# Five score masks of a banded attention kernel: 256 of 384 columns written into PSUM by ScalarE ahead of the half, 128 left to TensorE

## The chip, the core and the metric

The kernel runs on one core of a Trainium2 chip. The metric is the device time of one execution in microseconds (us); the median of three runs is given. TensorE is called PE, VectorE DVE, ScalarE ACT, GpSimd POOL and SyncE SP, as in the profile. PE's matmuls and its loads of weights have rows of their own (PE and PEld). A later version counts as faster or slower when its time differs from this one's.

## The reference

A tower over 32 sequences of 256 tokens with 192 features. Four token layers come first, then one causal attention layer and a routed feed-forward layer with 16 experts. The token layer is the part that matters here:

```
for l in range(4):
    q, k, v = heads(h @ Wq[l] + bq[l]), heads(h @ Wk[l] + bk[l]), heads(h @ Wv[l] + bv[l])   # 12 heads of 16
    a = band_attention(q, k, v, mask)      # |i - j| <= 64, softmax over allowed keys
    h = layer_norm(h + a @ Wo[l] + bo[l], ln1_s[l], ln1_b[l])
    f = gelu(h @ W1[l] + b1[l])            # 192 -> 768
    h = layer_norm(h + f @ W2[l] + b2[l], ln2_s[l], ln2_b[l])
```

The scores that the band excludes are set to a large negative number before the softmax.

## The kernel before, in words

**Work and stages.** A turn is one sequence in one layer, so there are 32 x 4 = 128 turns of the token stage. Two sequences are in flight side by side, s = 0 and s = 1, each with its own four PSUM banks (`bank[s][0..3]`, 512 f32 columns each). The program runs in halves; in each half every engine works on up to five turns that stand at different stages: G (transposes of the hidden state, q and k), V (v, and the stacking of q and k), F (row-wise scores, for the row maxima), K (key-wise scores, exponentials, products with v, output projection, first layer norm) and B (feed-forward, second layer norm). In one half F and B have the same s as G, and V and K have the other; in the next half the roles swap, V becomes F and F becomes K. The first four halves have no B. The order on each engine is written out by hand in `tensor_token`, `scalar_token`, `vector_token`, `pool_token` and, for the queue of SP, `half`. Semaphores keep the engines in step: `ph.wait` waits for a count, `ph.inc` raises one when the instruction is done.

**The scores.** Both kinds of scores are kept as 384 columns: 192 keys for each of two blocks of 128 queries, or the reverse. A mask goes into the bank first and two bf16 matmuls of 192 columns add to it. `pe_scores` runs over 14 steps: step i has the key-wise scores of head i of turn K (`pe_scores2`) and the row-wise scores of head i - 2 of turn F (`pe_scores1`). So PE begins with the keys of heads 0 and 1, the rows of head 0, the keys of head 2, the rows of head 1, the keys of head 3, and so on; behind steps 6, 10 and 13 stand products with v (`pe_products`). The mask is written by PE itself, as a matmul of the unit matrix with the mask (`pe_mask`, L382): `maskb` for rows, `mseq` for keys (the latter is made by POOL for each sequence in `pool_masks`, L1150 and L1152, semaphore "ms"). For the keys of heads 7, 8, 9 and 11 ACT writes all 384 columns instead, from inside its own loop of exponentials (L664, semaphore "wm"), and PE only adds.

**Who waits for whom in the loop.** The keys' scores use three banks in turn (`keys_bank`), so from head 3 on PE waits for the exponential (L661, semaphore "p") that reads head h - 3. The rows' scores use four banks and wait from head 4 on for the row maxima of DVE (L885, semaphore "mx"), which take two heads at a time. Before the first keys' scores of a half PE also needs the turn's maxima, which SP brings into `qkT` by two transfers (L1203, L1206, semaphore "mT"). SP issues its transfers in order: the store of a finished turn (L1411), the residual (L1389), the transposes of the stack (L1400), the next hidden state (L1361) and the maxima.

**ACT's order in a half.** Twelve exponentials with the copy of the transposed h1 (L680) behind the second, the copies of outputs, hidden state, v, q and k, then a table load for Gelu, six gelus of 256 columns (L717, semaphore "g"), and a dummy activation (`table`, L695) that brings the Exp table back. The gelus read the six banks that `up_bank` names:

```
return (bank[s][0], bank[s][3], bank[1 - s][2], bank[s][1], bank[s][2], bank[1 - s][3])[f][:, 0:S]
```

Of these, banks 0, 1 and 3 of s take the next half's keys of heads 0, 1 and 2, and banks 2 and 3 of 1 - s take the next half's rows of heads 0 and 1. The matmuls that fill them (`pe_up`, L512 and L515) write columns 0 to 255. On PE the order behind those is the down projection of the first three slices (L526), the transposes of h1 (L483, L484), the other three slices, and then the next half's scores.

The causal stage later in the program (`scalar_causal`, `tensor_causal`) uses the same helpers with other masks: its `pe_mask` adds 256 columns in one matmul, and its products have 128 and 256 columns.

Of the kernel before, what the change touches and what calls it, by code (L numbers as in the profile page):

```python
# [33 lines left out]
T = S // P  # L34
FF = 768
FC = FF // P
# [19 lines left out]
SCOLS = 384  # L56
# [6 lines left out]
MASK_LINKS = 1  # L63
# [18 lines left out]
PROD = (6, 10, 13)  # L82
WRITTEN = {6: (7, 8, 9), 10: (11,)}
WRITTEN_HEADS = (7, 8, 9, 11)
LEAD = 2


# [126 lines left out]
def tower(nc, a, hbuf, am_d, xs, sd, out, B, L, V):  # L214
# [4 lines left out]
    with ExitStack() as ctx:  # L219
# [6 lines left out]
        bank = [[banks[s][:, i, :] for i in range(4)] for s in ST]  # L226
# [14 lines left out]
        eyeb = sb("eyeb", [P, P], BF16)  # L241
        maskf = sb("maskf", [P, 4, SCOLS], F32)
        maskb = sb("maskb", [P, 4, SCOLS], BF16)
# [11 lines left out]
        qk = sbs("qk", [P, T, 2, NH, DH], F32)  # L255
# [14 lines left out]
        mseq = sbs("mseq", [P, SCOLS], BF16)  # L270
# [46 lines left out]
        common = dict(  # L317
            h_in=16, r_in=16, hT_ps=1, hT=1, qk_ps=2, v_ps=1, qk=2, v=1, stk=1, xp=32,
            qh=2, sc1=NH, mx=NH // 2, m=1, mr=16, mT=16, sc2=NH, p=NH, pv=NH, ot=1, otT_ps=2, att=1,
            aT_ps=1, aT=1, wo_ps=1, var1=1, rstd1=1, h1=1, h1T_ps=1, h1T=1)  # L320
        ctx.callback(sem.close)
        layer_sems = Semaphores(nc)
        tok = Phase(layer_sems, dict(
            common, tb=2, am_in=16, ms=1, wm=len(WRITTEN_HEADS), ml=MASK_LINKS, hb2=1, w1_ps=FC, g=FC, w2_ps=1, r2=1, var2=1, rstd2=1, h2=1,
            h_st=16, sl=TOK_STACK_LINKS, fl=MAX_LINKS, bl=TOK_BACK_LINKS, b2=FFN_LINKS), "t",
            ("h1", "h1T", "r2", "h_st", "xp", "tb"))
        em = Phase(layer_sems, dict(el=EMBED_LINKS, var=1, rstd=1), "e", ())
# [12 lines left out]
        def pe_hidden_T(ph, pe, G, F, causal):  # L340

            s = G.s
            if F:
                ph.wait(pe, "mx", F.s, F.it, 5)
            if not causal:
                ph.wait(pe, "h_in", s, G.it)
            elif not (isinstance(G.it, int) and G.it == 0):
                ph.wait(pe, "x0", s, G.it - 1)
            ph.inc(pe_transposes((h1 if causal else hcur)[s], bank[s][2]), "hT_ps", s)
# [26 lines left out]
        def pe_mask(ph, dst, mask):  # L376


            part = lambda x: x[:, 0:SCOLS]
            if ph is not tok:  # L380
                part = lambda x: x[:, 0:SCOLS].rearrange("p (x c) -> p x c", c=P)[:, 0:3:2, :]
            nc.tensor.matmul(part(dst), eyeb[:], part(mask), start=True, stop=ph is not tok)  # L382

        def pe_scores1(ph, pe, F, K, h, masks, qcols, causal):

            s = F.s
            if h == 0:
                ph.wait(pe, "xp", s, F.it)
            if h == 0:
                ph.wait(pe, "v", s, F.it)  # L390
            if h == 2 and K:
                ph.wait(pe, "y" if causal else "r2", K.s, K.it, 0)
            if h == 3:
                ph.wait(pe, "h1T", s, F.it, 0)
            if h >= 4 and h % 2 == 0:
                ph.wait(pe, "mx", s, F.it, h // 2 - 1)
            dst = bank[s][(h + 2) % 4]
            pe_mask(ph, dst, maskb[:, masks, :])
            for t, (c0, f0, w) in enumerate(qcols):
                last = nc.tensor.matmul(dst[:, c0:c0 + w], qT[s][:, h, t * P:(t + 1) * P],  # L400
                                        kT[s][:, h, f0:f0 + w], start=False,
                                        stop=(t == T - 1), skip_group_check=ph is not tok)
            ph.inc(last, "sc1", s)

        def keys_bank(ph, s, h):
            return bank[s][(0, 1, 3)[h % 3]]

        def pe_scores2(ph, pe, K, V, h, kcols):


            s = K.s
            written = ph is tok and h in WRITTEN_HEADS
            if h == 2 and ph is not tok:
                ph.wait(pe, "sT", s, K.it, 0)
            if h == 1 and V:
                ph.wait(pe, "qk", V.s, V.it)
            if h == 0:
                ph.wait(pe, "mT", s, K.it)
            if h == 0 and ph is tok:
                ph.wait(pe, "ms", s, K.it)  # L420
            dst = keys_bank(ph, s, h)
            if written:
                ph.wait(pe, "wm", s, K.it, WRITTEN_HEADS.index(h) + 1)
            elif h >= 3:
                ph.wait(pe, "p", s, K.it, h - 2)
            if not written:
                pe_mask(ph, dst, mseq[s] if ph is tok else maskb[:, 3, :])
            for t, (c0, f0, w) in enumerate(kcols):
                last = nc.tensor.matmul(dst[:, c0:c0 + w], kT[s][:, h, t * P:(t + 1) * P],  # L429
                                        qT[s][:, h, f0:f0 + w], start=False,  # L430
                                        stop=(t == T - 1), skip_group_check=ph is not tok or written)
            ph.inc(last, "sc2", s)

        def pe_products(ph, pe, K, g, kcols):
# [52 lines left out]
        def up_bank(s, f):  # L487

            return (bank[s][0], bank[s][3], bank[1 - s][2], bank[s][1], bank[s][2], bank[1 - s][3])[f][:, 0:S]
# [29 lines left out]
        def pe_down(ph, pe, B, slices):  # L519


            s = B.s
            for f in slices:
                ph.wait(pe, "g", s, B.it, f + 1)
                for t in range(T):
                    last = nc.tensor.matmul(bank[1 - s][0][:, t * D:(t + 1) * D],  # L526
                                            flat_pT(s)[:, f * S + t * P:f * S + (t + 1) * P], w2[:, f, :],
                                            start=(f == 0 and t == 0), stop=(f == FC - 1), skip_group_check=True)
            if f == FC - 1:
                ph.inc(last, "w2_ps", s)  # L530
# [31 lines left out]
        def pe_scores(ph, pe, V, F, K):  # L562
            causal = ph is not tok
            qcols, kcols, masks = (CAUSAL_Q, CAUSAL_K, 2) if causal else (BAND_COLS, BAND_COLS, 0)
            for i in range(NH + LEAD):
                if F and i >= LEAD:
                    pe_scores1(ph, pe, F, K, i - LEAD, masks, qcols, causal)
                if K and i < NH:
                    pe_scores2(ph, pe, K, V, i, kcols)
                if K and i in PROD:  # L570
                    pe_products(ph, pe, K, PROD.index(i), kcols)

        def tensor_token(ph, pe, G, V, F, K, B):

            pe_scores(ph, pe, V, F, K)
            if G:
                pe_hidden_T(ph, pe, G, F, False)
            if V:
                pe_v(ph, pe, V)
            if K:  # L580
                pe_output(ph, pe, K)
            if G:
                pe_qk(ph, pe, G, F)
            if K:
                pe_att_T(ph, pe, K)
            if B:
                pe_up(ph, pe, B, G, F, UP_BEGIN)
            if K:
                pe_project(ph, pe, K)
            if B:  # L590
                pe_up(ph, pe, B, G, F, UP_REST)
            if B and V:
                ph.wait(pe, "v", V.s, V.it)
            if B:
                pe_down(ph, pe, B, range(0, NPAIR))
            if K:
                pe_h1_T(ph, pe, K, h1)
            if B:
                pe_down(ph, pe, B, range(NPAIR, FC))

        def tensor_causal(ph, pe, G, V, F, K, B):

# [90 lines left out]
        def table(ph, B, k, func):  # L693

            ph.inc(nc.scalar.activation(spare[B.s][:, k:k + 1], zero[:], func), "tb", B.s)  # L695

        def scalar_token(ph, act, G, V, F, K, B):
            if K:
                act_probabilities(ph, act, K, B)
            elif B:  # L700
                act_h1(ph, act, B)
            if G:
                act_hidden(ph, act, G)
            if V:
                act_v(ph, act, V, K, False)
            if G:
                act_top(ph, act, G)
            if K:
                act_att(ph, act, K)
            if B:  # L710
                s = B.s
                ph.wait(act, "tb", s, B.it, 0)
                table(ph, B, 0, ACT.Gelu)
                act.wait_ge(w_ffn, B.wf)
                for f in range(FC):
                    ph.wait(act, "w1_ps", s, B.it, f + 1)
                    ph.inc(nc.scalar.activation(flat_pT(s)[:, f * S:(f + 1) * S],  # L717
                                                up_bank(s, f), ACT.Gelu, bias=b1[:, f:f + 1]), "g", s)
                table(ph, B, 1, ACT.Exp)

        def scalar_causal(ph, act, G, V, F, K, B):
# [617 lines left out]
        with nc.Block() as block:  # L1339
# [232 lines left out]
            common, tb=2, x0=1, var0=1, rstd0=1, lg_ps=1, ex=1, sig=1, sh_ps=FC, sg=3, sh=3, sT_ps=1, sT=1,  # L1572
# [588 lines left out]
```

How the kernel before makes its waits and increments, by code:

```python
def wait_apart(eng, sem, value, held, held_value):  # L139
    eng.lower_val(value)
    eng.wait_ge(held, held_value)
    eng.wait_ge(sem, value)
# [37 lines left out]
    def wait(self, eng, key, s, it, k=None):  # L184
        assert k != 0 or key in self.lifted, key
        eng.wait_ge(self.sem[key][s], self.value(key, it, k))
# [163 lines left out]
        def pe_qk(ph, pe, G, F):  # L351
            s = G.s
            ph.wait(pe, "hT", s, G.it)
            if F:
                ph.wait(pe, "mx", F.s, F.it)
            if G.wqk is not None:
                pe.wait_ge(w_qk, G.wqk)
            for t in range(T):
                for c in range(2):
                    last = nc.tensor.matmul(bank[s][1 + t][:, 0:2 * D], hTa[s][rows_of(c), c, t * P:(t + 1) * P],
                                            wqk[rows_of(c), c, :], start=(c == 0), stop=(c == 1))
                ph.inc(last, "qk_ps", s)
# [1 line left out]
        def pe_v(ph, pe, V):  # L364
            s = V.s
            dst = bank[s][0]
            if V.wv is not None:
                pe.wait_ge(w_v, V.wv)
            for t in range(T):
                for c in range(2):
                    last = nc.tensor.matmul(dst[:, t * D:(t + 1) * D], hTa[s][rows_of(c), c, t * P:(t + 1) * P],
                                            wv[rows_of(c), c, :], start=(c == 0), stop=(c == 1))
            ph.inc(last, "v_ps", s)
# [92 lines left out]
        def pe_project(ph, pe, K):  # L467
# [1 line left out]
            ph.wait(pe, "aT", s, K.it)  # L469
            if K.wb is not None:
                pe.wait_ge(w_back, K.wb)
            for t in range(T):
```

## Time and profile before

| what | value |
|---|---|
| median of three runs | 5204.06 us (5203.84 to 5209.34) |
| span of the profiled execution | 5197.8 us |
| outside the span, by the median | 6.3 us |
| PE busy | 4916.7 us, 95% |
| DVE busy | 3497.7 us, 67% |
| ACT busy | 2695.5 us, 52% |
| POOL busy | 1162.8 us, 22% |
| mean granted TensorE clock | 0.978 |

The span runs from the first to the last instruction of one execution under the profiler; no other time of that execution is given, so the median of the runs stands beside it. The busy shares are means over the whole program, whose stages differ: the token stage with its 128 turns fills the first two thirds of the span, the causal stage and the routing follow, and the experts are last.

### The profile page before, as it was taken

To read this page: it belongs to the slowest core of one execution; us is meant where nothing else is said; L and a number is where in the kernel's file an instruction comes from. 1 tells how busy PE (TensorE), PEld (TensorE's weight loads), DVE (VectorE), ACT (ScalarE), POOL (GpSimd) and SP (SyncE) were. 2 spreads that over 40 slices of the span, in tenths; PEclk is the share of its full clock that TensorE was granted. 3 is DMA by queue.
4 is the path that set the end of the run, shared out by engine and by line. 5 is a ranking of instruction groups with operands and counts; after the bars stand their busy time and mean duration, and the time that the engine had idled before them with its cause. 6 is when DMAs were issued, how large, how long until landed. Compare 5 with 4: busy or idle time off the path is not lost. (4 is left out here: it accounts for less than half of the span.)

```text
span 5197.8 us, 118240 instructions
## 1 busy us (share of the span) xinstructions
PE 4916.7 (95%) x41336; PEld 3812.0 (73%) x41336; DVE 3497.7 (67%) x9027; ACT 2695.5 (52%) x5640; POOL 1162.8 (22%) x1094
## 2 busy tenths in 40 slices
PE   5999999999999999999999999979999964999998
PEld 4888888788888788888788888757777742666656
DVE  7888877677777677777677777578888855443432
ACT  2666666666666566666666666535555530111111
POOL 3333321111111111111111111100000001545453
PEclk8999999999999999999999999989999986999999
DMA  6555554444444444444544444344444420333232
GB/s 133 109 109 109 109 108 102 104 95 96 98 95 101 104 97 96 97 96 94 112 96 95 94 94 94 71 98 100 98 103 104 98 79 18 75 83 91 67 92 44
DMA packets 1258683, 488.27 MB, mean 94 GB/s; under 512 B 1062275, under 2 KB 1245216, under 8 KB 1258560
## 3 DMA queue, kind: packets, MB, share of 16 engines
q1 hardware_dynamic: 1230816, 449.78, 39.4%
q0 software_dynamic: 27744, 36.92, 4.3%
q8 instruction: 69, 1.13, 0.1%
q14 instruction: 54, 0.44, 0.0%
HBM read 162.17 MB, written 60.28 MB: 43 GB/s over the span
## 5 line engine op out<-in xcount | busy, mean ns | idle before, releaser
L661 ACT ACTIVATE pT<-banks 128x384 f32<-128x384 f32 x1920 | 874.5, 494 | 512.9 <-PE banks L429 508.7
L885 DVE TENSOR_REDUCE mx<-banks 128x4 f32<-128x768 f32 x768 | 719.4, 950 | 247.8 <-PE banks L400 247.8
L1142 POOL TENSOR_TENSOR rstd<-ve,half 128x2 f32<-128x2 f32 x288 | 215.9, 750 | 2677.3 <-DVE ve L791 2677.3
L382 PE MATMUL banks<-maskb,eyeb 128*128 128x384 bf16 (+1 forms) x2304 | 724.0, 314 | 61.4 <-DMA qkT<-stack 22.5
L400 PE MATMUL banks<-qkT 128*128 128x192 bf16 (+2 forms) x3840 | 635.2, 248 | 0.0
L429 PE MATMUL banks<-qkT 128*128 128x192 bf16 (+2 forms) x3840 | 631.5, 247 | 0.6 <-ACT banks L664 0.5
L526 PE MATMUL banks<-w,pT 128*128 128x192 f32 x3072 | 554.5, 330 | 0.0
L526 PEld LDWEIGHTS banks<-w,pT 128*128 128x128 f32 x3072 | 492.7, 190 | 42.4 <-issue 21.9
L512 PE MATMUL banks<-nT,w 128*128 128x256 f32 x1920 | 472.6, 382 | 7.0 <-DMA b<-in_b 3.1
L400 PEld LDWEIGHTS banks<-qkT 128*128 128x128 bf16 x3840 | 379.4, 99 | 107.3 <-issue 2.5
L717 ACT ACTIVATE pT<-banks,b 128x256 f32<-128x256 f32 x768 | 293.7, 481 | 310.1 <-PE banks L515 310.1
L360 PE MATMUL banks<-wqk,hTa 97*128 97x384 f32 (+1 forms) x1280 | 448.3, 492 | 5.7 <-ACT hTa L672 2.7
L429 PEld LDWEIGHTS banks<-qkT 128*128 128x128 bf16 x3840 | 369.2, 98 | 84.4 <-ACT banks L664 1.4
L448 PE MATMUL banks<-pT,vaug 128*32 128x192 f32 (+3 forms) x10752 | 413.5, 284 | 2.1 <-ACT pT L661 1.2
L695 ACT ACT_TABLE_LOAD x320 | 410.6, 1283 | 5.9
L512 PEld LDWEIGHTS banks<-nT,w 128*128 128x128 f32 x1920 | 347.1, 191 | 42.4 <-DMA b<-in_b 3.6
L448 PEld LDWEIGHTS banks<-pT,vaug 128*32 128x32 f32 x10752 | 284.2, 109 | 121.4 <-issue 49.7
L2033 PE MATMUL ps_u<-exp_xT,exp_wu 64*128 64x512 f32 x768 | 362.0, 591 | 1.5
L2033 PE MATMUL ps_g<-exp_xT,exp_wg 64*128 64x512 f32 x768 | 361.9, 591 | 0.0
L1777 POOL DMA_INDIRECT out<-exp_yb,exp_idx x128 | 275.0, 2148 | 332.9 <-DVE exp_yb L1945 307.2
L382 PEld LDWEIGHTS banks<-maskb,eyeb 128*128 128x128 bf16 x2304 | 225.7, 98 | 163.4 <-DVE mx L885 47.0
L382 PE MATMUL banks<-mseq,eyeb 128*128 128x384 bf16 x1024 | 334.9, 327 | 9.6 <-DMA qkT<-mrT 5.3
(234 smaller groups left out, 9145.0 us busy)
## 6 DMA issues: line engine op xcount, KB each, us to landing
hcur<-hbuf SPq DMA_DIRECT2D x160, 192.0 KB, 2.5
resid<-hbuf SPq DMA_DIRECT2D x160, 192.0 KB, 2.5
amb<-am_d SPq DMA_DIRECT2D x130, 192.0 KB, 3.1
hbuf<-hout SPq DMA_DIRECT2D x128, 192.0 KB, 2.0
exp_wg<-in_ewg SPq DMA_DIRECT2D x16, 768.0 KB
exp_wu<-in_ewu SPq DMA_DIRECT2D x16, 768.0 KB
exp_wd<-in_ewd SPq DMA_DIRECT2D x16, 576.0 KB
xs<-xr SPq DMA_DIRECT2D x32, 272.0 KB, 2.2
```

What stands on the lines that cost most here:

```text
L360: last = nc.tensor.matmul(bank[s][1 + t][:, 0:2 * D], hTa[s][rows_of(c), c, t * P:(t + 1) * P], wqk[rows_of(c), c, :], start=(c == 0), sto ...
L382: nc.tensor.matmul(part(dst), eyeb[:], part(mask), start=True, stop=ph is not tok)
L400: last = nc.tensor.matmul(dst[:, c0:c0 + w], qT[s][:, h, t * P:(t + 1) * P], kT[s][:, h, f0:f0 + w], start=False, stop=(t == T - 1), skip_ ...
L429: last = nc.tensor.matmul(dst[:, c0:c0 + w], kT[s][:, h, t * P:(t + 1) * P], qT[s][:, h, f0:f0 + w], start=False, stop=(t == T - 1), skip_ ...
L448: last = nc.tensor.matmul(dst[32 * j:32 * j + 32, at + f0:at + f0 + w], vaug[s][:, t, 4 * g + j, :], pT[s][:, (4 * g + j) % NPT, c0:c0 + w ...
L512: nc.tensor.matmul(up_bank(s, f), w1[:, f % 2, up_cols(ph, f)], nT[s][:, f % 2, :], start=True, stop=False)
L526: last = nc.tensor.matmul(bank[1 - s][0][:, t * D:(t + 1) * D], flat_pT(s)[:, f * S + t * P:f * S + (t + 1) * P], w2[:, f, :], start=(f == ...
L661: ph.inc(nc.scalar.activation(pT[s][:, h % NPT, :], keys_bank(ph, s, h)[:, 0:SCOLS], ACT.Exp, scale=SCALE), "p", s)
L695: ph.inc(nc.scalar.activation(spare[B.s][:, k:k + 1], zero[:], func), "tb", B.s)
L717: ph.inc(nc.scalar.activation(flat_pT(s)[:, f * S:(f + 1) * S], up_bank(s, f), ACT.Gelu, bias=b1[:, f:f + 1]), "g", s)
L885: last = nc.vector.tensor_reduce(mx[s][:, :, at].rearrange("p t h -> p h t"), src[:, :, 0:SCOLS].rearrange("p h (t k) -> p h t k", t=T), A ...
L2033: return nc.tensor.matmul(dst[k % 3][:], w[u][rows, c, f * P:(f + 1) * P], xT[rows, c, n0:n0 + HALF], start=start, stop=stop)
```

## The change

For the keys of heads 0, 1 and 2 and the rows of heads 0 and 1, ACT copies columns 0 to 255 of the mask into the bank, behind the six gelus of the half before and ahead of the dummy that loads the Exp table (`act_masks_ahead`). PE adds the remaining 128 columns (`pe_mask_rest`) where it added 384. PE waits for each copy on "ka" or "ra"; ACT waits for the gelu that read the bank and for the key mask. In the halves that have no B, PE writes the 256 columns itself at the end of the half (`pe_begin_masks`).

```diff
+KEYS_AHEAD = (0, 1, 2)
+ROWS_AHEAD = (0, 1)
+AHEAD = 256
...
+        def pe_mask_rest(dst, mask):
+
+            nc.tensor.matmul(dst[:, AHEAD:SCOLS], eyeb[:], mask[:, AHEAD:SCOLS], start=False, stop=False,
+                             skip_group_check=True)
+
+        def rows_bank(s, h):
+            return bank[s][(h + 2) % 4]
+
+        def pe_begin_masks(ph, pe, G, V, F):
...
+            for h in KEYS_AHEAD if F else ():
+                ph.inc(nc.tensor.matmul(keys_bank(ph, F.s, h)[:, 0:AHEAD], eyeb[:], mseq[F.s][:, 0:AHEAD], start=True,
+                                        stop=True), "ka", F.s)
+            for h in ROWS_AHEAD if V else ():
+                ph.inc(nc.tensor.matmul(rows_bank(V.s, h)[:, 0:AHEAD], eyeb[:], maskb[:, 0, 0:AHEAD], start=True,
+                                        stop=True), "ra", V.s)
...
-            dst = bank[s][(h + 2) % 4]
-            pe_mask(ph, dst, maskb[:, masks, :])
+            dst = rows_bank(s, h)
+            ahead = ph is tok and h in ROWS_AHEAD
+            if ahead:
+                ph.wait(pe, "ra", s, F.it, ROWS_AHEAD.index(h) + 1)
+                pe_mask_rest(dst, maskb[:, masks, :])
+            else:
+                pe_mask(ph, dst, maskb[:, masks, :])
...
-            if not written:
+            ahead = ph is tok and h in KEYS_AHEAD
+            if ahead:
+                ph.wait(pe, "ka", s, K.it, KEYS_AHEAD.index(h) + 1)
+                pe_mask_rest(dst, mseq[s])
+            elif not written:
                 pe_mask(ph, dst, mseq[s] if ph is tok else maskb[:, 3, :])
...
+            if not B and (F or V):
+                pe_begin_masks(ph, pe, G, V, F)
...
+        AFTER_UP = {(0, 0): 0, (0, 1): 3, (0, 2): 1, (1, 0): 2, (1, 1): 5}
+
+        def act_masks_ahead(ph, act, V, F, B):
+
+
+            if F:
+                ph.wait(act, "ms", F.s, F.it)
+            for h in range(max(len(KEYS_AHEAD), len(ROWS_AHEAD) + 1)):
+                if F and h in KEYS_AHEAD:
+                    ph.wait(act, "g", B.s, B.it, AFTER_UP[0, h] + 1)
+                    ph.inc(nc.scalar.copy(keys_bank(ph, F.s, h)[:, 0:AHEAD], mseq[F.s][:, 0:AHEAD]), "ka", F.s)
+                if V and h - 1 in ROWS_AHEAD:
+                    ph.wait(act, "g", B.s, B.it, AFTER_UP[1, h - 1] + 1)
+                    ph.inc(nc.scalar.copy(rows_bank(V.s, h - 1)[:, 0:AHEAD], maskb[:, 0, 0:AHEAD]), "ra", V.s)
...
                                                up_bank(s, f), ACT.Gelu, bias=b1[:, f:f + 1]), "g", s)
+                act_masks_ahead(ph, act, V, F, B)
                 table(ph, B, 1, ACT.Exp)
```

## Rows read from the trace of the kernel before

**Rows 1.** The page: the span, and busy time of TensorE.
```profile
span 5197.8 us, 118240 instructions
...
PE 4916.7 (95%) x41336; PEld 3812.0 (73%) x41336; DVE 3497.7 (67%) x9027; ACT 2695.5 (52%) x5640; POOL 1162.8 (22%) x1094
```

**Rows 2.** Windows: busy us of each engine (instructions), granted clock, DMA share, GB/s.
```profile
1500.00:1525.60 25.60, 25.55 (x232) 20.65 (x230) 18.24 (x48) 16.11 (x35) 4.84 (x5) 1.00 0.46 95
...
800.00:1000.00 200.00, 194.26 (x1736) 155.90 (x1733) 137.05 (x353) 120.40 (x254) 35.18 (x37) 1.00 0.51 110
```

**Rows 3.** Waits of the weight loads, 600 to 3300 us: total, times, longest.
```profile
PEld banks L382 <- DVE mx L885: 28.3, 104, 0.3
```

**Rows 4.** Timeline of PE in a score loop: start, duration, line, instruction.
```profile
1516.70 0.33 PE L382 MATMUL banks<-mseq,eyeb 128*128 128x384 bf16 x1
1516.87 0.33 PE L429 MATMUL banks<-qkT 128*128 128x192 bf16 x2
1517.03 0.33 PE L382 MATMUL banks<-mseq,eyeb 128*128 128x384 bf16 x1
...
1518.34 0.33 PE L382 MATMUL banks<-mseq,eyeb 128*128 128x384 bf16 x1
...
1520.31 0.33 PE L382 MATMUL banks<-mseq,eyeb 128*128 128x384 bf16 x1
```

**Rows 5.** Timeline of PE in the causal stage, with 128-column and 256-column products.
```profile
3711.75 0.33 PE L400 MATMUL banks<-qkT 128*128 128x128 bf16 x2
3711.80 0.27 PE L400 MATMUL banks<-qkT 128*128 128x256 bf16 x1
3711.91 0.27 PE L382 MATMUL banks<-maskb,eyeb 128*128 128x256 bf16 x1
```

**Rows 6.** Timeline of ACT, from the gelus to the next half.
```profile
1511.50 2.29 ACT L717 ACTIVATE pT<-banks,b 128x256 f32<-128x256 f32 x6 [2.30 <-PE banks L515]
1513.81 1.28 ACT L695 ACT_TABLE_LOAD   x1
1515.11 0.20 ACT L695 ACTIVATE spare<-zero 128x1 f32<-128x1 f32 x1
1517.23 0.87 ACT L661 ACTIVATE pT<-banks 128x384 f32<-128x384 f32 x2 [1.92 <-PE banks L429]
...
1521.22 1.30 ACT L664 CAST banks<-mseq 128x384 f32<-128x384 bf16 x3
...
1524.33 0.49 ACT L664 CAST banks<-mseq 128x384 f32<-128x384 bf16 x1
...
1542.83 0.87 ACT L661 ACTIVATE pT<-banks 128x384 f32<-128x384 f32 x2 [1.86 <-PE banks L429]
```

**Rows 7.** Groups of ACT's copies by form: count, busy us, mean ns.
```profile
L664 ACT CAST banks<-mseq 128x384 f32<-128x384 bf16 x484 | 216.3, 485 | 0.0
...
L668 ACT COPY oT<-banks 128x256 f32<-128x256 f32 x125 | 46.5, 372 | 100.2 <-PE banks L448 100.2
```

**Rows 8.** Timeline of POOL: the key mask of a turn F.
```profile
1523.06 1.14 POOL L1152 TENSOR_TENSOR mseq<-maskf,amb 128x384 bf16<-128x384 f32 x1
```

**Rows 9.** Timeline of DVE in the score loop.
```profile
1516.99 0.56 DVE L1048 TENSOR_TENSOR hout<-banks,resid 128x384 f32<-128x384 f32 x1 [0.30 <-PE banks L526]
1518.54 0.96 DVE L885 TENSOR_REDUCE mx<-banks 128x4 f32<-128x768 f32 x1 [0.99 <-PE banks L400]
...
1521.07 0.17 DVE L791 TENSOR_SCALAR ve<-mv 128x2 f32<-128x2 f32 x1
1522.06 0.96 DVE L885 TENSOR_REDUCE mx<-banks 128x4 f32<-128x768 f32 x1 [0.82 <-PE banks L400]
```

**Rows 10.** Timeline of SP's queue: a store, and the maxima's copy.
```profile
1526.29 0.40 SPq L1411 DMA_DIRECT2D hbuf<-hout  x1
...
1538.63 0.69 SPq L1206 DMA_DIRECT2D qkT<-mrT  x1
```

**Rows 11.** Timeline of ACT in the causal stage: a copy under the Silu table.
```profile
3706.37 0.34 ACT L748 COPY sT<-banks 16x256 f32<-16x256 f32 x1
3706.74 1.28 ACT L695 ACT_TABLE_LOAD   x1
```

More of the change, by code:

```diff
@@ L323, in tower @@
         tok = Phase(layer_sems, dict(
-            common, tb=2, am_in=16, ms=1, wm=len(WRITTEN_HEADS), ml=MASK_LINKS, hb2=1, w1_ps=FC, g=FC, w2_ps=1, r2=1, var2=1, rstd2=1, h2=1,
+            common, tb=2, am_in=16, ms=1, wm=len(WRITTEN_HEADS), ka=len(KEYS_AHEAD), ra=len(ROWS_AHEAD), ml=MASK_LINKS, hb2=1, w1_ps=FC, g=FC, w2_ps=1, r2=1, var2=1, rstd2=1, h2=1,
             h_st=16, sl=TOK_STACK_LINKS, fl=MAX_LINKS, bl=TOK_BACK_LINKS, b2=FFN_LINKS), "t",
@@ L382, in pe_mask @@
             nc.tensor.matmul(part(dst), eyeb[:], part(mask), start=True, stop=ph is not tok)
+        def pe_mask_rest(dst, mask):
[4 more added lines that the diff above has]
+        def pe_begin_masks(ph, pe, G, V, F):
+            if V and not F:
+                ph.wait(pe, "qk", V.s, V.it)
+            if G and F:
+                ph.wait(pe, "qk", G.s, G.it)
+            if F:
+                ph.wait(pe, "ms", F.s, F.it)
+            for h in KEYS_AHEAD if F else ():
[4 more added lines that the diff above has]
+                                        stop=True), "ra", V.s)
         def pe_scores1(ph, pe, F, K, h, masks, qcols, causal):
@@ L401, in pe_scores1 @@
                                         kT[s][:, h, f0:f0 + w], start=False,
-                                        stop=(t == T - 1), skip_group_check=ph is not tok)
+                                        stop=(t == T - 1), skip_group_check=ph is not tok or ahead)
             ph.inc(last, "sc1", s)
@@ L430, in pe_scores2 @@
                                         qT[s][:, h, f0:f0 + w], start=False,
-                                        stop=(t == T - 1), skip_group_check=ph is not tok or written)
+                                        stop=(t == T - 1), skip_group_check=ph is not tok or written or ahead)
             ph.inc(last, "sc2", s)
@@ L695, in table @@
             ph.inc(nc.scalar.activation(spare[B.s][:, k:k + 1], zero[:], func), "tb", B.s)
+        AFTER_UP = {(0, 0): 0, (0, 1): 3, (0, 2): 1, (1, 0): 2, (1, 1): 5}
+        def act_masks_ahead(ph, act, V, F, B):
+            if F:
+                ph.wait(act, "ms", F.s, F.it)
[6 more added lines that the diff above has]
+                    ph.inc(nc.scalar.copy(rows_bank(V.s, h - 1)[:, 0:AHEAD], maskb[:, 0, 0:AHEAD]), "ra", V.s)
         def scalar_token(ph, act, G, V, F, K, B):
```

## The prediction

> **What bounds the kernel now.** I began with the page. The profiled execution spans 5197.8 us and TensorE is busy for 4916.7 us of it, 95% [rows 1]. The median of the runs shown is 5204.06 us, so 6.3 us lie around the span; I make the sum against the span and take the same amount off the median. Next I cut the token stage by windows. In one half period of 25.6 us PE is busy for 25.55 us, at a granted clock of 1.00 of full speed (the 2.4 GHz level), while VectorE has 18.24 and ScalarE 16.11 us [rows 2]. So PE's stream sets the length of a half, and work taken out of it shortens the half unless somebody PE waits for stays where it was. The waits of PE's weight loads name the only engine that PE waits for in the score loop with any size: DVE's row maxima, 28.3 us in 104 waits, 0.27 us each [rows 3]. The remaining questions belong to the timelines: what a mask matmul costs PE, and how long ScalarE has for five more copies.
>
> **What leaves PE.** In the score loop the matmuls start back to back: mask at 1516.70, its two products from 1516.87, the next mask at 1517.03, and eleven heads later the mask at 1520.31. That is 3.61/11 = 0.328 us for a head of 384+192+192 columns, and 0.16 to 0.17 us of it is the mask [rows 4]. In the token stage no 128-column bf16 matmul stands, but the causal stage has them: one starts at 3711.75, its 256-column successor at 3711.80, and the next mask at 3711.91 [rows 5]. So 128 columns take 0.05 us and 256 take 0.11, in proportion to the columns, and a weight load behind a 128-column matmul is still hidden. The shortened mask thus gives back 256 columns at 2.4 GHz, 0.107 us. It saves no instruction, its weight load stays, and the waits on "ka" and "ra" are met more than 1 us early (below). The heads after these five already carry a wait each ("p" or "mx") and stand at the same 0.328 us [rows 4], so I cost a met wait at nothing; the price if that is wrong is bounded by the whole gap I can read, about 0.01 us each, 0.05 us a half.
>
> How often: 32 sequences in 4 layers make 128 turns. ScalarE writes only where a B turn is present, so two turns of the keys' masks and three of the rows' masks stay on PE at the start: 126 x 3 + 125 x 2 = 628 masks. 628 x 0.107 = **67 us**, 0.533 us in a full half.
>
> **What ScalarE gets.** The last of six gelus ends at 1511.50 + 2.29 = 1513.79; the table load follows at 1513.81, the dummy Exp at 1515.11 for 0.20, and then ScalarE is idle for 1.92 us (1.86 in the next half) until the first head's scores are there at 1517.23 [rows 6]. The five copies go in front of that table load. A 128x256 bf16-to-PSUM copy isn't in the trace. Nearest are the 128x256 copy out of PSUM, 372 ns, and the 128x384 copy into PSUM from the same mask tile, 485 ns [rows 7]; three of the latter in a row take 1.30 us [rows 6], so each further one costs (1.30-0.49)/2 = 0.405, an overlap of 0.08. I take 0.372-0.08 = 0.29 each, 1.46 us in all. Lower bound: exponentials in a pair take 0.87 us [rows 6], an overlap of 0.11, which makes it 5 x 0.26 = 1.3. Upper bound: five of the longer copies without overlap, 2.43. The waits on "g" inside ask for gelus that the same engine issued earlier; the last of the six is asked for only ahead of the fifth copy. The wait on "ms" is for the key mask that GpSimd finishes at 1523.06 + 1.14 = 1524.20 [rows 8], well ahead of the copies of that half, whose following exponentials begin at 1542.83 [rows 6]; queued behind it on ScalarE are the Exp load and the next half's exponentials, and PE waits for those.
>
> The copies then end at 1515.25, and PE asks for the first at 1516.70 and for the fifth about 1 us later. With 1.46 us ScalarE is ready at 1515.31 + 1.46 = 1516.77. The first head's scores come 0.107 earlier than now, at 1517.12. So 0.35 us are to spare (0.29 in the other half). And a late first exponential doesn't hold PE at once: the first mask that waits for it is that of head 3, at 1518.34 now [rows 4] and 0.53 earlier, 1517.81, afterwards; the exponential, 0.49 us long, would end at 1517.61. Together some 0.5 us may be lost on ScalarE before PE waits. Copies of 1.96 us in total are free, copies of 1.96+0.53 = 2.5 us eat the whole gain. The upper bound of 2.43 us just fits, with 0.06 us a half left; the longer copy's spacing, 5 x 0.405 = 2.03, would lose 0.07.
>
> The Trainium skill (ScalarE: Activation LUTs, What ACT_TABLE_LOAD costs) prices an ACTIVATE with immediate operands at 186 ns + 0.833 ns per element with 93 ns of overlap; my estimate from that page is 1.62 us for the five, still inside the free part.
>
> **Whether the 0.53 us survives.** It arises in the first five masks of the score loop. DVE's first row maximum waits 0.99 us for PE, and its input (the second layer norm's sum) is done at 1516.99+0.56 = 1517.55, so it can begin 0.53 earlier; DVE's block up to the variance ends at 1521.07+0.17 and the third maximum waits another 0.82 us for PE [rows 9]. DVE therefore follows PE, and the 0.27 us wait of PE behind the fourth maximum moves along unchanged. SyncE's chain, which ends in the copy of the maxima that the next half's first scores need, starts with the store of the normed rows at 1526.29 and issues that copy at 1538.63 [rows 10]. Its start hangs on DVE's last norm step inside the loop, which moves by 0.53; PE's work from the loop's end to the next first mask is untouched. So the distance between the two stays. Each engine's first shift is PE's, and the period shortens by what PE lost. I take something off at the changes of layer: between 800 and 1000 us PE is busy for 194.26 of 200 us [rows 2], so it stands some 5 us there, and what it waits for, the next layer's weights, may keep its time; two halves at each of three changes may lose their 0.53, 3 us. The sum: 67 - 3 = 64 us, the span 5197.8 - 64 = 5134, the time 5204 - 64 = **5140 us**.
>
> **Rivals.**
> 1. ScalarE is late in part: copies cost 0.4 to 0.49 us. Then 0.07 to 0.47 of the 0.53 us is lost, and the time is 5149 to 5199. For it: copies into PSUM of this width aren't in the trace. Against: both neighbours, scaled, lie under 0.4.
> 2. The saving turns into a wait on the maxima's transfer or on DVE: PE gets to the next half's first mask early and stands. If that transfer kept its place in time, all is lost, 5204. For it: the copy is issued at 1538.63, only 3.7 us before the next half's first mask (which I put at 1542.83 - 0.53 = 1542.30, as far ahead of the first exponential as in the half shown) [rows 4, 6, 10]. Against: its trigger is inside the shortened loop.
> 3. Slower: the switch of tables behind the copies costs more than now, either by a second load (1.30 us, start to next start) because Copy needs its own table behind Gelu, or by a drain. An extra 1.30 us less the 0.5 us that are free leaves 0.8, more than 0.533 by 0.27; by 125 halves this gives +34 us, 5238. It decides from 1.03 us extra on. Against: in the causal stage a Copy runs under the Silu table and is followed by one load alone, which begins 0.03 us after it [rows 11], and the Exp load begins 0.02 us behind the last gelu, the dummy 0.02 us behind the load [rows 6]. By a drain of 1.38 us, which the same section of the Trainium skill (ScalarE: Activation LUTs, What ACT_TABLE_LOAD costs) adds to each switch, the time would be about 5247 (an estimate from that page); the trace shows 0.02 us in its place.
> 4. That PE keeps the columns can be left out: the instruction's operand is 128 columns wide in the diff.
>
> **How the numbers follow.** From no change a measurement of this kernel can tell about 0.2%, 10 us. The forecast has 0.80 (5132 to 5148, 8 us to either side for the 5.5 us between the fastest and the slowest run shown and for the layer changes). Rival 1 has 0.09, rival 2 0.04, rival 3 0.05, and 0.02 is for more gain than 67 us. The range 5131 to 5160 holds the forecast and the nearer half of rival 1, about 0.84. Faster by over 0.2%: 0.80+0.02+0.08 = 0.90; within: rival 2 and the far end of rival 1, 0.05; slower: 0.05.
>
> **What would show it.** Windows of one half: 25.07 us in place of 25.6, PE still busy to within 0.1 us. PE's timeline: the masks of heads 0 to 2 of the keys and 0 and 1 of the rows as 128x128 forms, 0.05 us before their products, and heads at 0.22 us in that stretch. ScalarE: five copies of 0.37 to 0.40 us between the gelus and the Exp load, in 1.4 to 1.65 us, 126 x 3 + 125 x 2 of them, and an idle time of 0.2 to 0.4 us before the first exponential. Waits: no new entry of PE for ScalarE's copies, and the one on the fourth maximum still at 0.27. The prediction is wrong if PE's weight loads wait for ScalarE's exponentials at head 3 or 4 of the loop, if a third table load per half is there, or if the first mask waits for the maxima's copy.

## The result, and the profile after

| what | before | after |
|---|---|---|
| median | 5203.95 us (4 runs, 5200.96 to 5209.34) | 5141.02 us (4 runs, 5137.81 to 5145.2) |
| ratio | | 0.9881, 95% interval 0.9867 to 0.9895 |
| span of the profiled execution | 5197.8 us | 5136.0 us |
| PE busy | 4916.7 us | 4854.4 us |
| ACT busy | 2695.5 us | 2869.2 us |

The kernel is 62.9 us faster (1.2%), where 64 were forecast. PE's busy time fell by 62.3 us and the span by 61.8. From the first turn's first exponential to the last turn's, the stretch of the token stage that the change touches, PE's busy time fell by 65.8 us (3240.0 to 3174.3) and the time by 66.1 (3268.9 to 3202.8): there, what left PE left the time. ACT works 174 us more in all; the run without its copies, below, takes the same time.

The windows of two halves after the change answer to [rows 2]; the columns are the same. A half is 25.08 us on the mean (25.06 and 25.10 in turn), and PE is still busy to within 0.05 us of it.

```profile
1480.00:1505.08 25.08, 25.03 (x232) 20.49 (x230) 18.29 (x48) 17.53 (x39) 4.83 (x5) 1.00 0.49 101
1505.08:1530.16 25.08, 25.04 (x232) 20.48 (x230) 18.19 (x48) 17.52 (x39) 4.84 (x5) 1.00 0.46 93
800.00:1000.00 200.00, 194.39 (x1801) 157.79 (x1800) 141.34 (x364) 135.66 (x303) 36.85 (x39) 1.00 0.50 106
```

PE's timeline of the changed kernel, which answers to [rows 4]: each of the five short masks is followed by its products 0.05 to 0.06 us later, and the heads stand 0.22 us apart (1486.19, 1486.41, ..., 1487.30) where they stood 0.328 apart. The sixth head has its 384 columns again.

```profile
1486.19 0.22 PE L391 MATMUL banks<-mseq,eyeb 128*128 128x128 bf16 x1
1486.25 0.33 PE L467 MATMUL banks<-qkT 128*128 128x192 bf16 x2
1486.41 0.22 PE L391 MATMUL banks<-mseq,eyeb 128*128 128x128 bf16 x1
...
1487.30 0.33 PE L387 MATMUL banks<-mseq,eyeb 128*128 128x384 bf16 x1
1487.46 0.33 PE L467 MATMUL banks<-qkT 128*128 128x192 bf16 x2
```

ACT's timeline of the same half, which answers to [rows 6]: the first copy starts 0.15 us before the gelus end, at 1480.99 + 2.30 = 1483.29; the five stand 0.30 to 0.31 us apart, and the Exp load follows 1.50 us behind the end of the gelus. Before the first exponential ACT is idle for 0.33 us where it was 1.92 (0.26 in the other half).

```profile
1480.99 2.30 ACT L772 ACTIVATE pT<-banks,b 128x256 f32<-128x256 f32 x6 [2.30 <-PE banks L553]
1483.14 0.72 ACT L747 CAST banks<-mseq 128x256 f32<-128x256 bf16 x2
1483.74 0.42 ACT L750 CAST banks<-maskb 128x256 f32<-128x256 bf16 x1
1484.05 0.42 ACT L747 CAST banks<-mseq 128x256 f32<-128x256 bf16 x1
1484.36 0.42 ACT L750 CAST banks<-maskb 128x256 f32<-128x256 bf16 x1
1484.79 1.28 ACT L735 ACT_TABLE_LOAD   x1
1486.08 0.20 ACT L735 ACTIVATE spare<-zero 128x1 f32<-128x1 f32 x1
1486.62 0.87 ACT L701 ACTIVATE pT<-banks 128x384 f32<-128x384 f32 x2 [0.33 <-PE banks L467]
```

ACT's groups by form over the whole execution (count, busy us, mean ns): 378 + 250 = 628 copies, the number forecast, and still 320 table loads.

```profile
L735 ACT ACT_TABLE_LOAD x320 | 410.6, 1283 | 5.8
L747 ACT CAST banks<-mseq 128x256 f32<-128x256 bf16 x378 | 142.7, 416 | 0.0
L750 ACT CAST banks<-maskb 128x256 f32<-128x256 bf16 x250 | 104.2, 417 | 0.0
```

The waits of the weight loads from 600 to 3250 us (total, times, longest) answer to [rows 3]. The wait for the fourth row maximum is what it was, and the list names no wait for a copy of ACT or for the exponential of head 0. The products' waits for the exponentials (L486) are an entry that the prediction passed over when it called the row maxima the only one of any size: 16.0 us in 102 waits before, 16.5 in 105 after, 0.16 us each in both. The last line, five waits of a half's first mask, belongs to the layer changes (below).

```profile
PEld banks L387 <- DVE mx L941: 28.4, 105, 0.3
PEld banks L486 <- ACT pT L701: 16.5, 105, 0.2
PEld banks L391 <- issue: 7.8, 5, 2.6
```

DVE's timeline, which answers to [rows 9]: the first row maximum of a half waits 0.46 us for PE, where it was 0.99, and the third still 0.82.

```profile
1487.50 0.96 DVE L941 TENSOR_REDUCE mx<-banks 128x4 f32<-128x768 f32 x1 [0.46 <-PE banks L434]
...
1491.02 0.96 DVE L941 TENSOR_REDUCE mx<-banks 128x4 f32<-128x768 f32 x1 [0.82 <-PE banks L434]
```

### The profile page after: what moved, and what is told of

Same layout as the page of the kernel before. It is cut to its first block and busy times, and to the rows that moved or that the text cites. A ratio compares the mean times of both kernels' runs of the same rounds, so it can differ in the third digit from the quotient of the medians.

```text
span 5136.0 us, 119450 instructions
## 1 busy us (share of the span) xinstructions
PE 4854.4 (95%) x41348; PEld 3789.3 (74%) x41348; DVE 3497.0 (68%) x9027; ACT 2869.2 (56%) x6268; POOL 1163.1 (23%) x1094
## 5 line engine op out<-in xcount | busy, mean ns | idle before, releaser
L701 ACT ACTIVATE pT<-banks 128x384 f32<-128x384 f32 x1920 | 861.2, 499 | 272.6 <-PE banks L467 266.9
L387 PE MATMUL banks<-maskb,eyeb 128*128 128x384 bf16 (+1 forms) x2048 | 639.2, 312 | 49.7 <-DVE mx L945 17.0
L434 PE MATMUL banks<-qkT 128*128 128x192 bf16 (+2 forms) x3840 | 635.1, 248 | 0.0
L467 PE MATMUL banks<-qkT 128*128 128x192 bf16 (+2 forms) x3840 | 618.6, 247 | 0.6 <-ACT banks L704 0.5
L434 PEld LDWEIGHTS banks<-qkT 128*128 128x128 bf16 x3840 | 368.8, 99 | 90.3 <-issue 2.0
L486 PE MATMUL banks<-pT,vaug 128*32 128x192 f32 (+3 forms) x10752 | 413.5, 284 | 2.1 <-ACT pT L701 1.2
L467 PEld LDWEIGHTS banks<-qkT 128*128 128x128 bf16 x3840 | 353.4, 98 | 59.3 <-ACT banks L704 1.4
L486 PEld LDWEIGHTS banks<-pT,vaug 128*32 128x32 f32 x10752 | 284.1, 109 | 121.4 <-issue 49.7
L365 PEld LDWEIGHTS banks<-wqk,hTa 97*128 97x128 f32 (+1 forms) x1280 | 232.1, 191 | 146.7 <-issue 8.1
L682 ACT ACTIVATE stack<-banks,live 128x384 bf16<-128x384 f32 x256 | 148.6, 580 | 297.1 <-PE banks L365 297.1
```

The source lines that it names most:

```text
L365: last = nc.tensor.matmul(bank[s][1 + t][:, 0:2 * D], hTa[s][rows_of(c), c, t * P:(t + 1) * P], wqk[rows_of(c), c, :], start=(c == 0), sto ...
L486: last = nc.tensor.matmul(dst[32 * j:32 * j + 32, at + f0:at + f0 + w], vaug[s][:, t, 4 * g + j, :], pT[s][:, (4 * g + j) % NPT, c0:c0 + w ...
L701: ph.inc(nc.scalar.activation(pT[s][:, h % NPT, :], keys_bank(ph, s, h)[:, 0:SCOLS], ACT.Exp, scale=SCALE), "p", s)
```

## The experiments

The forecast time could be right for a wrong reason, so the runs ask: is it the columns, are the copies free, how far are they free, does the place of a mask in the score loop matter, and what holds DVE up. All ratios are to the kernel before, run on the same chip; the interval is in brackets.

**Copies alone.** The changed kernel, with PE's whole mask written over what ACT copied.

```diff
-                pe_mask_rest(dst, maskb[:, masks, :])
+                nc.tensor.matmul(dst[:, 0:SCOLS], eyeb[:], maskb[:, masks, :], start=True, stop=True)
...
-                pe_mask_rest(dst, mseq[s])
+                nc.tensor.matmul(dst[:, 0:SCOLS], eyeb[:], mseq[s][:], start=True, stop=True)
```

> The changed kernel with its five ScalarE copies and all their waits, but TensorE writes the whole 384-column mask over them, so no column leaves TensorE. Theory (the time comes from TensorE's columns alone, and the copies lie in ScalarE's idle time of 1.9 us): the time of the kernel before, 5204 us within 10, a half of 25.6 us. Rival (the copies cost something on their own, by writing PSUM beside TensorE or by making the first exponential late): above 5214 us, 5 us for each 0.04 us that a half loses. Second rival (the gain comes from writing the banks early, not from the columns): nearer to 5141.

Measured: 5208.1 us (10 runs), ratio 1.0011 (1.0001 to 1.0020). The halves are 25.60 and 25.64 us long again. So the copies win nothing by themselves, and what they cost is at most the 0.2% of the interval. The medians differ by 5.5 us; the steady halves, as long as before, don't show where.

**Columns alone.** No copies and no waits for them; PE writes 128 columns of these five masks and the other 256 are left out, so the output isn't the reference's.

```diff
-            nc.tensor.matmul(dst[:, AHEAD:SCOLS], eyeb[:], mask[:, AHEAD:SCOLS], start=False, stop=False,
+            nc.tensor.matmul(dst[:, AHEAD:SCOLS], eyeb[:], mask[:, AHEAD:SCOLS], start=True, stop=True,
...
-                ph.wait(pe, "ra", s, F.it, ROWS_AHEAD.index(h) + 1)
...
-                ph.wait(pe, "ka", s, K.it, KEYS_AHEAD.index(h) + 1)
...
-            if not B and (F or V):
-                pe_begin_masks(ph, pe, G, V, F)
...
-                act_masks_ahead(ph, act, V, F, B)
```

> The changed kernel without the five copies and their waits: TensorE writes 128 mask columns and the other 256 of these five banks are left out of the mask (the output is not the reference's). Theory (the copies are free): the time of the changed kernel, 5141 us within 8, and 1.8 us of ScalarE idle before the first exponential in place of 0.3. Rival (the copies cost part of the gain): below 5133 us, at the least by the 5 us that the gain fell short of 67.

Measured: 5141.51 us, ratio 0.9883 (0.9867 to 0.9900), against 0.9881 for the change itself. The intervals are wider than the 5 us by which the gain missed 67, but the halves settle it: they are 25.06 and 25.10 us here as there, so those 5 us are not the copies'. The first exponential waits for PE 1.81 and 1.75 us in the two halves: the copies fill a stretch that was idle.

**How far ACT's time is free.** Two, then four more copies of 128x256 into tiles that nobody reads, behind the five.

```diff
                 act_masks_ahead(ph, act, V, F, B)
+                for i in range(2):
+                    nc.scalar.copy(scrap[i][:], maskb[:, 0, 0:AHEAD])
```

> The changed kernel with two more 128x256 copies on ScalarE, into a tile nobody reads, behind the five and ahead of the Exp load; at the spacing of 0.31 us measured for the five they add 0.62 us. The first exponential then starts 0.62 - 0.30 = 0.32 us late, of which the mask of head 3, 0.10 us behind the end of the exponential it waits for, covers 0.10. Theory (some 0.4 us are free on ScalarE and no more): 0.15 to 0.25 us of a half are lost, 5160 to 5173 us, and TensorE waits for the exponential at head 3. Rival (ScalarE has slack throughout, it is busy for 18 of 25 us): 5141 us within 8.

Measured: 5151.37 us, ratio 0.9903 (0.9887 to 0.9920). The loss is there, 10 us, but about half of the least that was expected. ACT's timeline of that run shows why. The load starts at 1497.40 and the first exponential at 1498.80, 0.09 us before the dummy Exp has ended. By that overlap the lateness is 0.2 us and not 0.32, and the mask of head 3 covers 0.1 of it.

```profile
1496.65 0.74 ACT L777 CAST scrap<-maskb 128x256 f32<-128x256 bf16 x2
1497.40 1.28 ACT L736 ACT_TABLE_LOAD   x1
1498.69 0.20 ACT L736 ACTIVATE spare<-zero 128x1 f32<-128x1 f32 x1
1498.80 0.85 ACT L702 ACTIVATE pT<-banks 128x384 f32<-128x384 f32 x2
```

The waits of PE's weight loads from 600 to 3250 us show the loss at head 3, in one half of every two:

```profile
PEld banks L388 <- ACT pT L702: 8.8, 50, 0.2
```

The half is 25.16 to 25.19 us, 0.10 longer than after the change, for 0.60 us of copies. If what is past the free part is lost in full, as the next run shows, 0.50 us were free behind the five copies' 1.50, 2.0 us in all; the prediction had put it at 1.96.

> The changed kernel with four more copies in place of the two of the run before, 1.2 us more than the five. The two-copy run lost 0.095 us a half, so its first exponential had passed the free part by that much; two further copies at 0.30 us each add 0.60 us. Theory (past the free part each us of ScalarE ahead of the Exp load is a us of the half): a half of 25.78 us, 125 x 0.60 = 75 us above 5151, so 5226 us, slower than the kernel before: the gain is turned over by 1 us more of ScalarE work. Rival (ScalarE catches up inside the loop, since TensorE waits for it at head 3 alone): under 5190 us.

Measured: 5222.78 us, ratio 1.0038 (1.0024 to 1.0052): slower than the kernel before. The half is 25.77 to 25.80 us. Past the free part two more copies cost 0.61 us a half, all of their 0.60. The waits of PE's weight loads from 600 to 3250 us name the place: the keys' mask of head 3, the sixth mask of a half, waits for the exponential, 71.7/98 = 0.73 us each.

```profile
PEld banks L388 <- ACT pT L702: 71.7, 98, 0.8
```

**Does any column count?** The kernel before, with the row masks of heads 6 to 9 cut to 128 columns; 256 columns of mask are left out there. Row masks change only the maximum that is subtracted.

```diff
-            pe_mask(ph, dst, maskb[:, masks, :])
+            late = ph is tok and h in (6, 7, 8, 9)
+            if late:
+                nc.tensor.matmul(dst[:, 256:SCOLS], eyeb[:], maskb[:, masks, 256:SCOLS], start=True, stop=False,
+                                 skip_group_check=True)
+            else:
+                pe_mask(ph, dst, maskb[:, masks, :])
```

> The kernel before, with the masks of the rows of heads 6 to 9 cut to 128 columns (256 columns of mask are left out there, the output is not the reference's): four times 0.107 = 0.43 us of TensorE's work per half are taken away, but behind head 5, where the row maxima run back to back on VectorE and TensorE waits 0.27 us for the fourth. Theory (a column counts only where TensorE sets the pace, ahead of head 5's row scores): almost nothing, 5195 to 5206 us, and TensorE's wait for the fourth maximum grows from 0.27 to 0.5 or 0.7 us. Rival (TensorE is busy for 25.55 of 25.6 us, so each column counts wherever it stands): 5204 - 128 x 0.43 = 5149 us.

Measured: 5202.37 us (10 runs), ratio 1.0000 (0.9990 to 1.0009). PE has 0.43 us less to do in each half and the half is as long as before. The waits of the weight loads, 600 to 3250 us, show where it went: 35.3/103 = 0.34 us at head 8, which waits for the third maximum, and 47.7/102 = 0.47 us at head 10, where it was 0.27.

```profile
PEld banks L382 <- DVE mx L890: 47.7, 102, 0.5
PEld banks L400 <- DVE mx L890: 35.3, 103, 0.3
```

So a busy share of 25.55 in 25.60 us doesn't make each column of PE worth its time. Between the row scores of head 5 and head 10 DVE sets the pace.

**What sets DVE's pace there.** The changed kernel, with POOL's key mask made later, when the fifth row maximum is done.

```diff
             ph.wait(pool, "h1", s, F.it, 0)
+            ph.wait(pool, "mx", s, F.it, 5)
...
+            if X and K:
+                pool_embed_rstd(pool, X)
             if F:
                 pool_masks(ph, pool, F)
-            if X:
+            if X and not K:
                 pool_embed_rstd(pool, X)
```

> The changed kernel; GpSimd makes the next key mask (two operations, 2.1 us) only when VectorE has done the fifth row maximum of that turn, in place of at once behind its power operation, and in the first layer the embedding's power operation goes ahead of it. In the trace the mask's operations stand beside VectorE's centring of the second layer norm, which takes 1.48 us there and 0.74 us at the other layer norm. Theory (the two engines hinder each other, and TensorE's wait for the fourth maximum hangs on that centring): the centring falls to about 0.75 us, TensorE's 0.27 us wait for the fourth maximum goes, and 0.15 to 0.27 us of each half are won, 5141 - 19 to 34, so 5107 to 5122 us. Rival (the centring is slow for another reason): 1.48 us stays and the time is 5141 within 8. Second rival (the mask comes too late for ScalarE's copies): above 5150.

Measured: 5106.96 us, ratio 0.9812 (0.9795 to 0.9828). This version beats both kernels, the changed one by 34 us. DVE's groups by form from 600 to 3200 us, first of the changed kernel and then of this one (count, busy us, mean ns): the centring of the second layer norm fell from 782 to 410 ns, the mean of the same operation at the first layer norm (413); the row maxima didn't change, 949 and 953.

```profile
L862 DVE SCALAR_TENSOR_TENSOR hout<-hout,mv,vec 128x192 f32<-128x192 f32 x206 | 152.6, 782 | 0.0
...
L862 DVE SCALAR_TENSOR_TENSOR h<-h,mv,vec 128x192 f32<-128x192 f32 x204 | 75.8, 413 | 0.0
```

```profile
L862 DVE SCALAR_TENSOR_TENSOR hout<-hout,mv,vec 128x192 f32<-128x192 f32 x208 | 76.8, 410 | 0.0
```

The timelines of POOL and DVE show the overlap. In the changed kernel POOL's two operations stand from 1490.94 to 1493.16 and the two centrings from 1491.89 to 1493.37:

```profile
1490.94 1.00 POOL L1206 TENSOR_TENSOR amb<-far,amb 128x384 f32<-128x384 f32 x1
1492.02 1.14 POOL L1208 TENSOR_TENSOR mseq<-maskf,amb 128x384 bf16<-128x384 f32 x1
...
1491.89 1.48 DVE L862 SCALAR_TENSOR_TENSOR hout<-hout,mv,vec 128x192 f32<-128x192 f32 x2
```

In the run with the later mask POOL begins at 1507.30, behind the centrings of that half and beside the last row maximum:

```profile
1504.03 0.74 DVE L862 SCALAR_TENSOR_TENSOR hout<-hout,mv,vec 128x192 f32<-128x192 f32 x2
...
1506.26 1.82 DVE L941 TENSOR_REDUCE mx<-banks 128x4 f32<-128x768 f32 x2
...
1507.30 1.03 POOL L1207 TENSOR_TENSOR amb<-far,amb 128x384 f32<-128x384 f32 x1 [4.18 <-DVE mx L941]
```

PE's wait for the fourth maximum is gone from the list of waits, and the half is 24.84 us.

**Is that bound apart from the change?** The same later mask in the kernel before (the same diff, line numbers aside).

> The kernel before with GpSimd's key mask made later, as in the run on the changed kernel that took 5107 us, and nothing of the change. Theory (the wait for the fourth maximum is a bound of its own, behind the five masks and apart from them, so the two gains add): 34 us under the kernel before, 5169 us within 6. Rival (it became a bound only because the change brought TensorE there earlier): within 10 us of 5204.

Measured: 5168.38 us, ratio 0.9932 (0.9916 to 0.9949), a half of 25.37 us. That is 37 us on the kernel before and 34 on the changed one, 0.24 us of a half in both: within the intervals the two gains add.

**The late columns once more.** The changed kernel with the later key mask, and the row masks of heads 6 to 9 cut as above (256 columns left out).

```diff
+            elif ph is tok and h in (6, 7, 8, 9):
+                nc.tensor.matmul(dst[:, 256:SCOLS], eyeb[:], maskb[:, masks, 256:SCOLS], start=True, stop=False,
+                                 skip_group_check=True)
             else:
                 pe_mask(ph, dst, maskb[:, masks, :])
```

> The changed kernel with the later key mask (5107 us), and the masks of the rows of heads 6 to 9 cut to 128 columns as in the run on the kernel before that won nothing (mask columns are left out). TensorE still waits at head 8 for the third maximum, which follows the row scores of head 5, but no longer at head 10. Theory (a column counts where no wait takes it back): heads 6 and 7 stand ahead of the wait at head 8 and give nothing, heads 8 and 9 give 2 x 0.107 = 0.21 us a half, 27 us, so 5080 us within 8. Rivals: all four count, 5107 - 54 = 5053 us; or none, 5107, if the products' wait for the exponentials takes the rest.

Measured: 5085.99 us, ratio 0.9770 (0.9754 to 0.9786). The half is 24.65 us, 0.19 shorter, nearer to two of the four masks (0.21) than to none or all. The waits from 600 to 3200 us keep the one at head 8, 36.0/105 = 0.34 us, and that at head 10 is not there.

```profile
PEld banks L432 <- DVE mx L944: 36.0, 105, 0.3
```

The cut that won nothing in the kernel before wins 21 us here, where DVE is no longer late for head 10. So what a column is worth depends on its place. The cut was not run on the changed kernel without the later key mask, so that the later mask alone makes the difference is argued from the waits.

## Why the prediction was right

The mechanism held: columns left PE, ACT's copies lay in idle time, and DVE and the queues followed. That the time came within 1.1 us of the forecast is in part luck, as the paragraph on the layer changes shows.

**PE's columns.** 0.107 us a mask and 0.533 a full half were forecast; the half went from 25.60 and 25.63 us to 25.06 and 25.10, 0.535 less. The columns-only run shows that all of it is this term. A met wait cost nothing that can be read: the five heads with short masks stand 0.22 us apart, which is 512 columns at the rate of the others.

**The copies.** I took 0.29 us each and 1.46 us together; 0.30 to 0.31 and 1.50 were measured. A single copy takes 0.416 us, above the range of 0.37 to 0.40 that I named for it, but its successor starts 0.11 us before its end, the larger of the two overlaps I had: two misses that nearly cancel in the sum. By the formula of the Trainium skill (ScalarE: Activation LUTs, What ACT_TABLE_LOAD costs) my estimate is 0.399 us for one copy and 0.306 for each further one. The trace's 0.416 and 0.305 agree better with it than with my scaled rows. The sum by that page for the five, 1.62 us, is above the measured 1.50, as the first copy overlaps with the last gelu too.

**The free part of ACT.** 1.96 us forecast, 2.0 measured by the two-copy run. Two misses cancel here as well: I counted 0.20 us of room at head 3 up to its mask, but the mask's weight load, which is what waits, starts 0.08 us earlier and leaves 0.11; and I left out the 0.09 us by which the first exponential overlaps with the dummy. Rival 1 needed copies above 0.39 us of spacing, and they are at 0.31. That it is a bound and no general slack is shown by the four-copy run, which turns the gain over.

**DVE and the queues follow.** The wait for the fourth maximum stayed at 28.4/105 = 0.27 us. DVE's first maximum waits 0.53 us less for PE and its third as long as before, so DVE moved along by what PE lost. On SP the store of the normed rows stands 16.14 us ahead of the next half's first mask in both traces, and the maxima's copy 3.4 and 3.3 us (medians, 600 to 3250 us). Rival 2 fell here. In a steady half no first mask waits for that transfer. At the layer changes five do stand, 7.8 us in all under "issue", where before three waits for the transfer (3.2 us) and two under "issue" (4.3 us) stood. For two of the five (masks at 934.35 and 1745.38 us) the transfer is the likely cause after the change too: SP issued it 2.3 us ahead of the mask, and ACT's copies had ended before that. The prediction had named such a wait as a sign of being wrong, but it stood before the change at about the same size. My reason, that DVE follows PE because its third maximum waits for PE, is supported from the other side: columns taken out behind that point gave nothing.

**The table switch.** Rival 3 fell: 320 loads as before, and the load begins 0.01 to 0.02 us behind the last copy, and the dummy 0.01 us behind the load, so no second cost stands there either.

**Layer changes.** I had taken off 3 us for the halves at the layer changes, without rows for each. In the two traces eight spacings between the first exponentials of successive halves stand out. They sum to 221.5 us before and 220.6 after, 0.8 us less, where 8 x 0.535 = 4.3 would have been full gain; so 3.5 us are lost there, and between 800 and 1000 us PE still stands for 5.6 of the 200. In the columns-only run the same eight sum to 222.3, no less than before. My reason, the next layer's weights, is half of it: from 600 to 3250 us PE's weight loads wait 6.9 us for the weights and biases, and 7.8 at the first masks.

This term does not explain why the gain stayed below 67 us, though. The token stage as a whole is 66.1 us shorter, since its first two spacings, while the pipeline fills, fell by 3.4 us, more than their share. The other 4.3 us came in outside it, 1.0 ahead and 3.3 behind. Behind it the change touches nothing, and the stretch from the last turn's first exponential to the end of the span is between 1854.6 and 1859.4 us long in the ten traces. So 64 forecast beside 62.9 measured is closer than these runs can tell, and to that extent luck.

The overlap that I left out shows in an expectation too: the loss of the two-copy run was half of the least I gave.

## What to carry to other kernels

A busy share near 100% says which engine paces the stage as a mean; what a piece of its work is worth is read at its place, by the next wait behind it and by whether that wait moves along. Before putting work into another engine's idle time, compute the free time as a sum: the idle time, plus how late its next result may be before the pacing engine asks for it. And where one engine's operation takes twice as long at one place as at another, look at what a third engine does beside it.

## What the runs showed of the hardware that was not expected

DVE's centring operation (two SBUF inputs, 128x192) took 782 ns on the mean where POOL's two operations on 128x384 ran beside it, and 410 ns where they didn't. Of a half's six row maxima, which read PSUM, one stands beside those operations in either run: it takes 959 ns where the others take 947 in the changed kernel, and 949 where the others take 954 with the later mask. The Trainium skill (SBUF — State Buffer, Who interferes with whom) says that a DVE instruction with two SBUF inputs contends with a GpSimd instruction that reads SBUF, and that on trn2 a tensor_reduce never does; the two traces agree with both. The slow centring stood in the trace before, at 1.48 us for two, and moving POOL's mask away from it won 37 us there.

ACT's first exponential overlaps with the dummy Exp ahead of it when its scores are already there: in the two-copy run it began 0.09 us before the dummy ended. In the changed kernel, where it waits for PE's scores, it began 0.33 us after.
